# Loading and splitting the expert weights during the last attention group

### Which function is being tuned?

```python
mod = (_silu(c) @ wmod).reshape(8, 6, 1, 256)      # sa, ca, ga, sb, cb, gb
h = layernorm(x) * (1 + ca) + sa
q, k, v = h @ Wq, h @ Wk, h @ Wv                   # 16 heads of 64
q, k = elu(q) + 1, elu(k) + 1
a = sigmoid(h @ Wa + ba + 2.0)
# per head and token: S = a*S + k v^T; z = a*z + k; out = (q S) / (q z + eps)
x = x + ga * (out @ Wo)
h = layernorm(x) * (1 + cb) + sb
p = softmax(maximum(h @ gate_W + gate_b, 1e-4))
w = maximum(p, 0.1) / total_of_top_2
comb = where(in_top_2, w, 0)
y = einsum('bsd,edf->bsef', h, expert_W) + expert_b
x = x + gb * einsum('bsef,bse->bsf', y, comb) / 2
```

### Which lines change?

The attention phase now loads and splits the expert weights. Raw pieces lie in x_in, xn, h32 and the q and k part of qk_sb; the high and low parts in w_all, in the places of the hi and lo parts of Wq and Wk. SP issues pieces 0 to 2 in step 2 of the last group and piece 3 in step 5. ScalarE copies pieces 0 and 1 in step 6 and 2 and 3 in step 7, behind its output copies. VectorE subtracts all four in step 7, behind the first half of the output projection. The expert phase has these loads, copies and subtractions no more.

```diff
+        w_all = keep.enter_context(nc.sbuf_tensor("w_all", [128, 6, KT * P_DIM], F32R))
+        def expert_weights(i):
+            return w_all[:, 2 * i:2 * i + 2, :].rearrange("p a n -> p (a n)").rearrange("p (k e d) -> p k e d", k=KT, e=EXPERTS)
+
+        ew_hi, ew_lo = expert_weights(0), expert_weights(1)
+        ew_raw = [t.rearrange("p (k n) -> p k n", k=KT) for t in
+                  (x_in[:, :, :].rearrange("p c d -> p (c d)"), xn[:, :, :].rearrange("p c d -> p (c d)"),
+                   h32[:, :, :].rearrange("p k n -> p (k n)"), qk_sb[:, CK:CK + 2 * GT])]
...
@@ attention_phase, sync
+                if isinstance(T, int) and T == NG - 1 and u == 2:
+                    sp.wait_ge(xn_ready, NG)
+                    load_experts(0)
+                    sp.wait_ge(hT_ps, NG * 2)
+                    load_experts(1)
+                    sp.wait_ge(z_ps, NG)
+                    sp.wait_ge(h_hi_ready, NG * 2)
+                    sp.wait_ge(h_lo_ready, NG * 2)
+                    load_experts(2)
+                if isinstance(T, int) and T == NG - 1 and u == 5:
+                    sp.wait_ge(s_ps, NG * PAIRS)
+                    sp.wait_ge(qs_ready, NG * PAIRS)
+                    load_experts(3)
...
+            def load_experts(q):
+                for e in range(EB * q, EB * (q + 1)):
+                    at = (e - EB * q) * D
+                    sp.dma_start(ew_raw[q][:, :, at:at + D], expert_W[e].rearrange("(k p) f -> p k f", p=128))\
+                      .then_inc(ew_loaded[q], 16)
...
@@ attention_phase, scalar, end of step
+                if isinstance(T, int) and T == NG - 1 and u >= 6:
+
+                    act.wait_ge(q_ps, NG * PAIRS)
+                    for q in range((u - 6) * 2, (u - 5) * 2):
+                        act.wait_ge(ew_loaded[q], 16 * EB)
+                        act.activation(piece(ew_hi, q), ew_raw[q], ACT.Copy).then_inc(ew_hi_split, 1)
...
@@ attention_phase, vector, step
+                if isinstance(T, int) and T == NG - 1 and u == 7:
+
+                    dve.wait_ge(k_ps, NG * PAIRS)
+                    for q in range(PIECES):
+                        dve.wait_ge(ew_hi_split, q + 1)
+                        dve.tensor_tensor(piece(ew_lo, q), ew_raw[q], piece(ew_hi, q).bitcast(F32), ALU.subtract)\
+                           .then_inc(ew_lo_split, 1)
...
@@ expert_phase, sync
-            for e in range(EXPERTS):
-                sp.dma_start(ew_raw[:, :, e, :], expert_W[e].rearrange("(k p) f -> p k f", p=128))\
-                  .then_inc(ew_loaded[e // EB], 16)
...
@@ expert_phase, scalar, first group
-                if leads(T):
-                    for q in range(EXPERTS // EB):
-                        act.wait_ge(ew_loaded[q], 16 * EB)
-                        act.activation(piece(ew_hi, q), piece(ew_raw, q), ACT.Copy).then_inc(hi_split, 1)
...
@@ expert_phase, tensor, y_block
-                    pe.wait_ge(lo_split, q + 1)
+                    pe.wait_ge(ew_lo_split, q + 1)
...
@@ expert_phase, vector
-            def split_low(q):
-                dve.wait_ge(hi_split, q + 1)
-                dve.tensor_tensor(piece(ew_lo, q), piece(ew_raw, q), piece(ew_hi, q).bitcast(F32), ALU.subtract)\
-                   .then_inc(lo_split, 1)
...
-                    elif leads(T):
-                        if k <= 2 * (EXPERTS // EB):
-                            split_low(k // 2 - 1)
```

More of the change, by code:

```diff
@@ L50 @@
 PT = P_DIM // 128
+EB = 512 // D
+PIECES = EXPERTS // EB
 VW = DH + 1
@@ L135, in adaln_block @@
         ident = keep.enter_context(nc.sbuf_tensor("ident", [128, 128], F32))
+        w_all = keep.enter_context(nc.sbuf_tensor("w_all", [128, 6, KT * P_DIM], F32R))
+        x_in = keep.enter_context(nc.sbuf_tensor("x_in", [128, NCH, D], F32))
+        xn = keep.enter_context(nc.sbuf_tensor("xn", [128, NCH, D], F32))
+        h32 = keep.enter_context(nc.sbuf_tensor("h32", [128, KT, GT], F32))
+        qk_sb = keep.enter_context(nc.sbuf_tensor("qk_sb", [128, CK + 2 * GT], F32))
+        ew_loaded = [keep.enter_context(nc.semaphore(f"ew_loaded{i}")) for i in range(PIECES)]
+        ew_hi_split, ew_lo_split = (keep.enter_context(nc.semaphore(f"ew_{h}_split")) for h in ("hi", "lo"))
+        def expert_weights(i):
[4 more added lines that the diff above has]
+                   h32[:, :, :].rearrange("p k n -> p (k n)"), qk_sb[:, CK:CK + 2 * GT])]
+        shared = (w_all, x_in, xn, h32, qk_sb, expert_W, ew_hi, ew_lo, ew_raw, ew_loaded, ew_hi_split, ew_lo_split)
         def psum(name, shape):
@@ L140, in adaln_block, with piece, attention_phase @@
         bank = single + [psum(name, [128, 2, 512]) for name in ("bank_scores", "bank_dense", "bank_nums")]
-        attention_phase(nc, tokens, Wq, Wk, Wv, Wo, Wa, ba, c, wmod, x1_dram, gates_dram, rows_dram, mod, ident, bank)
-        expert_phase(nc, x1_dram, gates_dram, gate_W, gate_b, expert_W, expert_b, out_tokens, mod, ident, bank)
-def attention_phase(nc, tokens, Wq, Wk, Wv, Wo, Wa, ba, c, wmod, x1_dram, gates_dram, rows_dram, mod, ident, bank):
+        attention_phase(nc, tokens, Wq, Wk, Wv, Wo, Wa, ba, c, wmod, x1_dram, gates_dram, rows_dram, mod, ident, bank, shared)
+        expert_phase(nc, x1_dram, gates_dram, gate_W, gate_b, expert_b, out_tokens, mod, ident, bank, ew_hi, ew_lo, ew_lo_split)
+def piece(t, q):
+    return t[:, :, EB * q:EB * (q + 1), :].rearrange("p k e d -> p k (e d)")
+def attention_phase(nc, tokens, Wq, Wk, Wv, Wo, Wa, ba, c, wmod, x1_dram, gates_dram, rows_dram, mod, ident, bank, shared):
+    w_all, x_in, xn, h32, qk_sb, expert_W, ew_hi, ew_lo, ew_raw, ew_loaded, ew_hi_split, ew_lo_split = shared
     with ExitStack() as ctx:
@@ L154, in attention_phase @@
         w_names = ["wq", "wk", "wv"]
-        w_hi = {n: sb(n + "_hi", [128, KT, P_DIM], F32R) for n in w_names}
-        w_lo = {n: sb(n + "_lo", [128, KT, P_DIM], F32R) for n in w_names}
+        w_hi = {n: w_all[:, 2 * i, :].rearrange("p (k n) -> p k n", k=KT) for i, n in enumerate(w_names)}
+        w_lo = {n: w_all[:, 2 * i + 1, :].rearrange("p (k n) -> p k n", k=KT) for i, n in enumerate(w_names)}
         wo_hi, wo_lo = (sb("wo_" + h, [128, PT, D], F32R) for h in ("hi", "lo"))
@@ L168, in attention_phase @@
         silu_t = sb("silu_t", [128, KT, BATCH])
-        x_in = sb("x_in", [128, NCH, D])
         x_res = sb("x_res", [128, NCH, D])
-        xn = sb("xn", [128, NCH, D])
         xo = sb("xo", [128, 2, D])
@@ L177, in attention_phase @@
         rstd = sb("rstd", [128, NCH])
-        h32 = sb("h32", [128, KT, GT])
         h_hi = [sb(f"h_hi{i}", [128, KT, GT + CK], F32R) for i in range(2)]
@@ L191, in attention_phase @@
         oT32 = sb("oT32", [128, GT])
-        qk_sb = sb("qk_sb", [128, CK + 2 * GT])
         eye, q_sb, k_sb = qk_sb[:, 0:CK], qk_sb[:, CK:CK + GT], qk_sb[:, CK + GT:CK + 2 * GT]
@@ L1016, in _, with expert_phase @@
             attention_steps(dve, step)
-def expert_phase(nc, x1_dram, gates_dram, gate_W, gate_b, expert_W, expert_b, out_tokens, mod, ident, bank):
-    EW = EXPERTS * D
-    EB = 512 // D
+def expert_phase(nc, x1_dram, gates_dram, gate_W, gate_b, expert_b, out_tokens, mod, ident, bank, ew_hi, ew_lo, ew_lo_split):
     BLOCKS = 2 * EXPERTS // EB
@@ L1030, in sem @@
             return ctx.enter_context(nc.semaphore(name))
-        ew_hi, ew_lo = (sb("ew_" + h, [128, KT, EXPERTS, D], F32R) for h in ("hi", "lo"))
-        ew_raw = sb("ew_raw", [128, KT, EXPERTS, D])
         eb_raw = sb("eb_raw", [EB_ROWS, D])
@@ L1062, in expert_phase @@
         HT, GATE, BIAS = bank[3][:, 0, :], bank[3][:, 1, :], [bank[4][:, i, :] for i in range(2)]
-        loaded = sem("e_loaded"); eb_loaded = sem("eb_loaded"); ew_loaded = [sem(f"ew_loaded{i}") for i in range(EXPERTS // EB)]; gb_loaded = sem("gb_loaded"); hi_split = sem("e_hi_split"); lo_split = sem("e_lo_split")
+        loaded = sem("e_loaded"); eb_loaded = sem("eb_loaded"); gb_loaded = sem("gb_loaded")
         fills = sem("e_fills")
@@ L1079, in expert_phase @@
         ADDS = BLOCKS * BLOCK_ADDS
-        def piece(t, q):
-            return t[:, :, EB * q:EB * (q + 1), :].rearrange("p k e d -> p k (e d)")
         block = ctx.enter_context(nc.Block())
```

### Where does the old version spend its time?

How to read it: one execution, slowest core, us unless ns; L and a number is a source line. 1 busy time by engine, 2 the same in 40 slices (tenths; PEclk the granted TensorE clock), 3 DMA queues, 4 the chain that set the end, 5 groups by cost and what they waited for, 6 DMA issues and landing times. The chain is left out here.

```text
span 3336.8 us, 128741 instructions
## 1 busy us (share of the span) xinstructions
PE 3224.1 (97%) x50858; PEld 2737.6 (82%) x50858; DVE 2442.7 (73%) x6617; ACT 1815.1 (54%) x4492; POOL 1434.8 (43%) x1117
## 2 busy tenths in 40 slices
PE   7999999999999999999999999999977999999999
PEld 6888888888888888888888888888865888878887
DVE  6777777777777777777777777777746787878786
ACT  5666666666666666666666666666632322222221
POOL 4444445545544454455455444444431222222222
PEclk9999999999999999999999999999997999999999
DMA  4222222222232222222222322222212111111110
GB/s 151 79 74 77 81 79 79 79 73 76 84 90 79 77 78 78 79 79 79 73 76 81 93 79 76 77 79 79 73 49 77 52 39 39 52 39 39 52 39 26
DMA packets 158608, 238.66 MB, mean 72 GB/s; under 512 B 30216, under 2 KB 82488, under 8 KB 157752
## 3 DMA queue, kind: packets, MB, share of 16 engines
q1 hardware_dynamic: 158008, 230.33, 21.9%
HBM read 194.58 MB, written 35.67 MB: 69 GB/s over the span
## 5 line engine op out<-in xcount | busy, mean ns | idle before, releaser
L447 POOL TENSOR_TENSOR qs_sb<-lam_bc,qk_sb 128x512 f32<-128x512 f32 x256 | 532.7, 2081 | 1069.0 <-DVE qk_sb L946 966.3
L554 ACT ACTIVATE kd_sb<-bank_scores,decay 128x64 f32<-128x64 f32 x2048 | 447.9, 330 | 285.4 <-PE bank_scores L822 276.1
L929 DVE SCALAR_TENSOR_TENSOR s_mid<-s_mid,lam_bc,bank_dense 128x65 f32<-128x65 f32 x1536 | 433.4, 282 | 54.8
L455 POOL TENSOR_TENSOR oT_lo<-oT,oT_hi 128x512 fp32r<-128x512 f32 x256 | 328.4, 1283 | 77.7 <-ACT oT_hi L531 77.7
L513 ACT ACTIVATE qk_sb<-bank 128x512 f32<-128x512 f32 x512 | 317.3, 620 | 52.5 <-PE bank L596 36.8
L1141 POOL TENSOR_TENSOR acc<-acc,gb 128x512 f32<-128x512 f32 x64 | 83.1, 1299 | 581.3 <-DVE acc L1313 558.2
L515 ACT ACTIVATE qk_sb<-qk_sb 128x512 f32<-128x512 f32 x512 | 323.3, 631 | 16.3
L981 DVE TENSOR_TENSOR p_sb<-bank_scores,decay 128x512 f32<-128x512 f32 x256 | 176.6, 690 | 202.2 <-ACT kd_sb L554 199.5
L952 DVE TENSOR_TENSOR_SCAN decay<-a_bc,eye 128x512 f32<-128x512 f32 x256 | 310.8, 1214 | 2.7 <-DMA a_bc<-rows_dram 2.4
L594 PE MATMUL bank<-wv_hi,h_hi 128*128 128x256 f32 x1024 | 306.8, 300 | 4.8 <-DVE qk_sb L944 4.1
L1313 DVE SCALAR_TENSOR_TENSOR acc<-bank,comb,acc 128x256 f32<-128x256 f32 x512 | 229.7, 475 | 105.6 <-ACT acc L1181 96.3
(11 more groups left out here) (198 smaller groups left out, 8561.4 us busy)
## 6 DMA issues: line engine op xcount, KB each, us to landing
a_bc<-rows_dram SPq DMA_DIRECT2D x512, 128.0 KB, 3.1
lam_bc<-rows_dram SPq DMA_DIRECT2D x512, 128.0 KB
x_in<-in_L_attn_x_dram SPq DMA_DIRECT2D x32, 512.0 KB, 6.0
x_res<-in_L_attn_x_dram SPq DMA_DIRECT2D x32, 512.0 KB, 4.1
x_dram<-x_res SPq DMA_DIRECT2D x32, 512.0 KB, 2.9
x<-x_dram SPq DMA_DIRECT2D x32, 512.0 KB, 3.3
out_dram<-x SPq DMA_DIRECT2D x32, 512.0 KB, 3.0
ew_raw<-in_L_ffn_expert_W_dram SPq DMA_DIRECT2D x8, 256.0 KB, 5.6
```

The lines of the kernel that those rows point to most:

```text
L447: pool.tensor_tensor(qs_sb[:, na, :], lam_bc[na][:, :], q_sb, ALU.mult).then_inc(qs_ready, 1)
L455: pool.tensor_tensor(oT_lo[:, u, :], oT32[:, :], oT_hi[:, u, :].bitcast(F32), ALU.subtract).then_inc(oT_lo_ready, 1)
L554: ins = act.activation(kd_sb[:, t, hd * DH:(hd + 1) * DH], KTR[:, hd, t * CK:(t + 1) * CK], ACT.Copy, scale=decay[:, hd, t, CK - 1:CK])
L929: dve.scalar_tensor_tensor(dst, src, lam_bc[nb][:, (ch + 1) * CK - 1:(ch + 1) * CK], U[ch], ALU.mult, ALU.add).then_inc(state_step, 1)
```

### What were the times without the change?

| what | value |
|---|---|
| median of 3 runs | 3340.37 us (3338.11 to 3342.51) |
| the profiled execution's time | 3338.53 us |
| its span | 3336.8 us |
| busy share: PE, PEld, DVE, ACT, POOL | 97%, 82%, 73%, 54%, 43% |
| mean granted TensorE clock | 0.991 |
| PE busy, granted clock in 2500 to 2514 us | 0.00 us, 0.52 |
| the same in 2514 to 2522 us | 3.24 us, 0.50 |
| the same in 2522 to 2532 us | 5.56 us, 0.67 |
| the same in 2532 to 2540 us | 5.76 us, 0.50 |
| the same in 2540 to 2560 us | 20.00 us, 0.96 |
| ew_raw loads (expert weights) | 8 of 256 KB, 5.6 us median to landing |
| a_bc loads (decay rows) | 128 KB each, 3.1 us median to landing |
| idle before the decay scan, L952, all 256 | 2.7 us |

### Did it help?

Run time stayed within half a per cent, down by 0.17%.

Timed again in 22 runs each, the kernel before took 3341.90 us (3337.39 to 3349.43) and the changed one 3337.01 us (3334.09 to 3341.80). The ratio is 0.9983, 95% interval 0.9976 to 0.9989: 5.7 us less, with 3.7 to 8.0 us as bounds (0.0017 x 3341.9; 0.0011 and 0.0024 likewise). The medians themselves lie 4.9 us apart. The profiled execution has a span of 3332.9 us beside 3336.8 us before.

A forecast was written before the change was run, and what follows sets the result against it. The latency-bound handover was taken to bound the change, VectorE's routing chain ending last, TensorE busy 97% of the span. Terms -4.8, -0.5 and -0.8 were written as about -5.5 us: 3334.9 us, 8 in 10 between 3331.0 and 3338.0.

The forecast's parts named there:

- The main cause: At the attention-to-experts handover: VectorE's routing chain ends last; four subtractions out give about 4.4 us, the exponential's wait about 0.5.
- The head: Small loads at the head of the expert phase no longer share DMA engines with 2 MB of weights: perhaps 0.5 us.
- The clock: At the handover, a shorter gap could keep TensorE at 2.4 GHz: up to 2 us, four chances in ten.
- The work moved earlier: Before VectorE's last attention output, 4.9 us of subtractions fit into 5.99 us idle; ScalarE nearly empty there; should be free.
- The rival: Six weight transfers landing 8 us late ahead of last pairs' decay rows: end near 3348 us; slower by over 0.2%: 0.04.

### Why was the prediction right, and where a step missed?

The forecast was 5.5 us less than the 3340.37 us known then: 3334.9 us (3331.0 to 3338.0), most likely a change within 0.2%. Measured were 3337.01 us, 0.17% less than before by the ratio, which is 5.7 us (3.7 to 8.0). Of the 2.1 us between 3334.9 and 3337.01, 1.5 is the kernel before, which took 3341.90 us in the longer series.

That 5.5 lies so near 5.7 is in part luck. The terms of the forecast, 4.8 us for VectorE's routing chain, 0.5 for small loads and 0.8 for the clock, add up to 6.1 us and not to the 5.5 that was written (and the 4.8 itself was 4.4 + 0.5). Two terms missed in opposite directions: the small loads gave 1.8 us and the clock nothing. What was measured, 4.8 + 1.8, is the 6.6 us by which the profiles show the changed stretch shortened: from the last attention output on VectorE to its last routing column it was 33.57 us and is 27.01.

**The main cause, and that step held.** VectorE's routing chain of the first expert group set the end of the handover, and the four residual subtractions stood in it. The forecast took 4.8 us out of this chain: 4.4 for the subtractions, 0.5 for the exponential that had waited behind ScalarE's copies. From its first routing operation to its last column the chain went from 11.21 to 6.44 us: 4.77 less. With the subtractions put back alone, that stretch grew from 27.0 to 30.9 us, and the kernel took 3341.99 us where the changed kernel, timed beside it, took 3336.47. With the copies back as well the stretch grew by 0.8 us more, and the exponential's wait went from 0.30 back to 1.05 us. So the split of the sum was about 3.9 + 0.8 rather than 4.4 + 0.5: each subtraction hid about 0.24 us of the dependent waits around it, not 0.1. TensorE's first block of expert products ended ahead of the routing columns, as forecast, by 2.38 us.

**The head was mis-sized.** "Perhaps 0.5 us more" for small loads at the start of the expert phase that no longer share the DMA engines with 2 MB of weights was 1.8 us. The gate bias, 4 KB, took 4.7 us to land with the weights issued right behind it. It took 2.9 us in the changed kernel and 3.0 us in the old kernel whose weight loads only waited until the small ones had landed. VectorE's first instruction of the phase waits for that load, so all of it counts in the stretch. The 4.7 us stand in a single profile, and in the time the 1.8 us were not resolved: the old kernel with its weights held back took 3343.51 us against 3343.19, a ratio of 1.0000 (0.9991 to 1.0008). The Trainium skill, "DMA: Bandwidth & Descriptors", section "Queues, rings and completion order", says that a ring's descriptors are consumed in order but that a later one may finish its write before an earlier one. No run here shows the order in which single descriptors were written, nor where in the path the 1.8 us go; the traces show that the small load lands later when the 2 MB follow at once.

**The clock gave nothing.** The forecast put 0.8 us on it (four chances in ten of up to 2 us). The clock did rise earlier: in the first block of expert products the matmuls turn from 0.63 to 0.40 us at 2524.5, and the transposed columns and the bias products took 0.64 and 0.74 us where they had taken 1.07 and 1.22. This term missed a wait: the forecast took the wait for the routing columns for the one that ends last, and behind it TensorE also waits for the next group's normalized rows. They come from VectorE's statistics through GpSimd and ScalarE, whatever TensorE's clock, and VectorE finishes these statistics right behind the last routing column; before and in the changed kernel:

```profile
2531.81 0.38 DVE L1326 BATCH_NORM_AGGREGATE mean_var<-stats 128x2 f32<-128x6 f32 x4
```

```profile
2528.35 0.38 DVE L1359 BATCH_NORM_AGGREGATE mean_var<-stats 128x2 f32<-128x6 f32 x4
```

So that wait grew from 1.56 to 2.48 us. The routing columns on TensorE lead by 3.47 us on the two time axes (2531.90 to 2528.43) and the transposes behind the wait by 3.46 (2536.44 to 2532.98), as the statistics do. By then the clock had fallen again, as the transposes' 1.12 us against 1.11 before shows, so nothing was saved behind the wait either. The busy time and granted clock by stretch (PE, PEld, DVE, ACT and POOL busy, clock, DMA share, GB/s) of the changed kernel:

```profile
2522.00:2532.00 10.00, 5.43 (x20) 3.84 (x20) 6.34 (x35) 2.28 (x6) 1.59 (x3) 0.84 0.01 2
2532.00:2540.00 8.00, 7.02 (x25) 5.80 (x26) 3.37 (x9) 4.07 (x7) 0.00 (x0) 0.62 0.00 0
```

The first was 0.67 and the second 0.50 before. The 0.62 is not a gain: the second stretch lies 3.5 us later in the work than it did. The matmuls behind the transposes are back at 0.40 us from 2538.09 on, where before they were at 0.42 us from 2541.61 on: sooner by just the 3.5 us of the shift.

**The work moved earlier was nearly free, with less room than forecast.** It was to fit 4.9 us of subtractions into the 5.99 us in which VectorE sat idle before its last attention output. They took 5.7 us, and 0.42 us of idle time was left. The second subtraction lasted 2.32 us in place of 1.22 while GpSimd was adding the residual (x_res) at the same time; its row in the changed kernel:

```profile
2495.26 2.14 POOL L469 TENSOR_TENSOR x_res<-x_res,xo 128x512 f32<-128x512 f32 x1 [5.34 <-DVE xo L906]
```

That add took 1.29 us before, and 1.28 with the subtractions put back alone, where each of these took 1.22 us again. The rows fit an alternation in which one waits for the other in whole instructions: the add ends at 2497.40, and the subtraction that began at 2496.17 ends 1.09 us behind that. The Trainium skill, "SBUF — State Buffer", section "Who interferes with whom", states that a VectorE instruction with two SBUF inputs contends with a GpSimd instruction that reads SBUF, and calls the contention for the shared ports an exclusive lock; the trace agrees, by the two ends 1.09 us apart. The two last attention outputs stand 6.75 us apart with the subtractions between them, 6.69 without them: the cost was 0.06 us.

**The rival did not come.** The slower case was that six weight loads ahead of the decay rows, were these to land 8 us late, would stall the drain of the last attention group and end the kernel near 3348 us. They were issued at 2451.09 in the changed kernel, between the decay rows of one pair and the next:

```profile
2451.09 1.10 SPq L412 DMA_DIRECT2D x_in<-in_L_ffn_expert_W_dram  x2
2452.23 0.98 SPq L412 DMA_DIRECT2D xn<-in_L_ffn_expert_W_dram  x2
2453.32 0.91 SPq L412 DMA_DIRECT2D h<-in_L_ffn_expert_W_dram  x2
2454.28 1.12 SPq L400 DMA_DIRECT2D a_bc<-rows_dram  x2
```

These decay rows (a_bc) were issued 4.33 us behind the pair's other rows, where it had been 1.13, so 3.2 us later. Their scan followed 8.7 us behind the issue, with no idle time before it:

```profile
2463.01 1.22 DVE L998 TENSOR_TENSOR_SCAN decay<-a_bc,eye 128x512 f32<-128x512 f32 x1
```

Between 2440 and 2480 us no scan waited.

**What is left.** The stretch gained 6.6 us. The two timed comparisons say 5.7 (3.7 to 8.0) and 7.4 (4.3 to 10.4), and these agree. The profiles' spans differ by only 3.9 us, since the changed kernel's carries 3 us from the first 60 us of the execution. With the subtractions put back the time rose by 5.5 us and the stretch by 3.9; from the last routing column to its end that profile took 806.9 us against 805.0 in the changed kernel profiled beside it, and why is not known.

The places of the tiles might cost something in the attention loop: at the last group but one, the four profiles with the new places stood 3.0 to 4.8 us behind that of the kernel before, the one with the old places 0.3. This does not show a cost. Both profiles with the old places caught quick executions (3338.53 and 3338.10 us, with medians of 3341.90 and 3343.51), and their lead may be no more than that. And from the store of the first group to that of the last but one, the changed kernel's first profile took 2293.4 us, the kernel before 2293.7 and the other one with old places 2292.6; the other three with new places took 2294.9 to 2297.7. The timings speak against a large cost: the kernel with only the loads early (new places, stretch 31.74 us) and the old kernel with its weights held back (old places, 31.88 us) both came to 1.0000 of the kernel before, within 3.0 us. A cost below that stays open.

### What carries over to other kernels?

At a handover that happens once, look for the chain of small dependent operations that ends last, and take foreign work out of it, even work that seems to fill its gaps: of a subtraction's 1.22 us, only a fifth was hidden. See whether the small operands that the first instruction of a phase waits for have something big issued right behind them: here that made 1.8 us in the profiles, too little for the timings to resolve. A gain of clock or of engine time in front of a wait that another chain ends is given back at that wait.

### What did the runs show of the hardware?

- A 4 KB load issued ahead of 2 MB on the same queue took 4.7 us to land in the one profile of the kernel before, and 2.8 to 3.0 us in the five profiles in which the 2 MB did not follow at once.
- VectorE's subtraction of 128x1024 with both inputs in SBUF took 2.32 us in place of 1.22 beside a GpSimd add, and this add 2.14 us in place of 1.29, in both profiles of the changed kernel.
- The 22 executions of the kernel before spread over 12 us (3337.39 to 3349.43), those of the changed one over 8 (3334.09 to 3341.80). At the start, the first group's normalization, four GpSimd operations, took either 4.83 to 4.84 or 6.96 to 6.99 us together in six profiles, and nothing in between. In the long case VectorE's subtraction of 128x2048 beside the fourth took 2.29 to 2.30 us, in the short case 2.54 to 2.60. The rows fit one engine waiting for the other, and which one waits differing by execution.
